# One 128-partition transfer for each piece of the upper channels, on the way in and out, and a new order for the weight loads and the work on them

## What was changed

A piece of the upper channels is loaded by one transfer with a rearranged source (two halves x 64 channels) into 128 partitions, instead of two transfers of 64 partitions. The upper channels of a pair of tiles are stored by one such transfer too, from SyncE for even pairs and from ScalarE for odd ones. ScalarE loads its table of functions first, and holds back the transfer of the prologue's weights until piece 1 of x has landed, and that of the scan's weights until piece 7 has. VectorE's small operations on the weights move from before the statistics to behind them. In the recurrence, `make_t1` waits for `r_ready` first and for the product of h second, where it was the other way round.

```diff
--- before.py
+++ after.py
@@ -59,6 +59,7 @@
 
     x_px = x.rearrange("c h w -> c (h w)")
     out_px = out.rearrange("c h w -> c (h w)")
+    out_halves = out_px[P:C, :].rearrange("c (k q) -> k c q", k=2)
     (w_at, w_size), (p_at, p_size) = weight_columns(C)
 
     ctx = ExitStack()
@@ -246,17 +247,17 @@
                 if kind == "low":
                     sp.dma_start(x_low[:, px], x_px[0:P, px]).then_inc(piece_loaded[i], 16)
                 else:
-                    for k in range(2):
-                        there = slice(k * HALF + px.start, k * HALF + px.stop)
-                        sp.dma_start(x_high[HALVES[k], px], x_px[P:C, there]).then_inc(piece_loaded[i], 16)
+                    halves = x_px[P:C, :].rearrange("c (k q) -> k c q", k=2)
+                    sp.dma_start(x_high[:, px], halves[:, :, px]).then_inc(piece_loaded[i], 16)
 
             for i, pair in enumerate(pair_order):
                 px = slice(pair * TILE, (pair + 1) * TILE)
                 sp.wait_ge(x_finished, 3 * i + 1)
                 sp.dma_start(out_px[0:P, px], x_low[:, px]).then_inc(stored, 16)
-                sp.wait_ge(x_finished, 3 * i + 3)
-                sp.dma_start(out_px[P:C, px], tile_of(x_high, pair)[LOW]).then_inc(stored, 16)
-            sp.wait_ge(stored, 4 * PAIRS * 16)
+                if i % 2 == 0:
+                    sp.wait_ge(x_finished, 3 * i + 3)
+                    sp.dma_start(out_halves[:, :, px], tile_of(x_high, pair)).then_inc(stored, 16)
+            sp.wait_ge(stored, 3 * PAIRS * 16)
 
         @block.gpsimd
         def _(pool):
@@ -316,9 +317,13 @@
 
         @block.scalar
         def _(act):
+            act.preload_act_table(ACT.Sigmoid)
+
+
+            act.wait_ge(piece_loaded[1], 16)
             act.dma_start(pro, prologue_weights).then_inc(w_loaded, 16)
+            act.wait_ge(piece_loaded[7], 16)
             act.dma_start(wts[:, :], weights).then_inc(w_loaded, 16)
-            act.preload_act_table(ACT.Sigmoid)
             act.wait_ge(bias_step, 1)
             b_in = w_at["b_ih"][0] + 2
             for k in (1, 3):
@@ -391,11 +396,12 @@
             for i, pair in enumerate(pair_order):
                 tile = TILES - 1 - pair
                 px = slice(tile * TILE, (tile + 1) * TILE)
-                there = slice(HALF + pair * TILE, HALF + (pair + 1) * TILE)
                 act.wait_ge(x_finished, 3 * i + 2)
                 act.dma_start(out_px[0:P, px], x_low[:, px]).then_inc(stored, 16)
-                act.wait_ge(x_finished, 3 * i + 3)
-                act.dma_start(out_px[P:C, there], tile_of(x_high, pair)[HIGH]).then_inc(stored, 16)
+                if i % 2 == 1:
+                    there = slice(pair * TILE, (pair + 1) * TILE)
+                    act.wait_ge(x_finished, 3 * i + 3)
+                    act.dma_start(out_halves[:, :, there], tile_of(x_high, pair)).then_inc(stored, 16)
 
         @block.tensor
         def _(pe):
@@ -617,20 +623,8 @@
             for c in range(2):
                 dve.memset(h[:, c, 1, :], 0.0).then_inc(h_zeroed, 1)
 
-            dve.wait_ge(w_loaded, 32)
-            dve.tensor_tensor(bz[:, :], b_ih[:, 1:2], b_hh[:, 1:2], ALU.add).then_inc(w_ready, 1)
-            dve.tensor_scalar(wo[:, :, :], wo[:, :, :], 0.25, None, ALU.mult).then_inc(w_ready, 1)
-            for lanes in HALVES:
-                dve.tensor_scalar(wr_minus[lanes, :], wh[lanes, 0, lanes], -1.0, None, ALU.mult).then_inc(w_ready, 1)
-
-
-            dve.memset(br[:, :], 0.0).then_inc(br_step, 1)
-            dve.wait_ge(br_step, 1)
-            dve.tensor_scalar(br[:, :], br[:, :], b_ih[:, 0:1], b_hh[:, 0:1], ALU.add, ALU.add).then_inc(br_step, 1)
-
-
             for i, (kind, first, n) in enumerate(pieces()):
-                dve.wait_ge(piece_loaded[i], 16 if kind == "low" else 32)
+                dve.wait_ge(piece_loaded[i], 16)
                 for m in range(first, first + n):
                     at, src = (m, x_low) if kind == "low" else (TILES + m, x_high)
                     dve.bn_stats(bn[:, at, :], tile_of(src, m)).then_inc(bn_done, 1)
@@ -676,6 +670,17 @@
             stat(dve.tensor_tensor(bseq[:, :], stat_ps[:, 16:17], weight("bi"), ALU.add))
             after(STATS)
 
+            dve.wait_ge(w_loaded, 32)
+            dve.tensor_tensor(bz[:, :], b_ih[:, 1:2], b_hh[:, 1:2], ALU.add).then_inc(w_ready, 1)
+            dve.tensor_scalar(wo[:, :, :], wo[:, :, :], 0.25, None, ALU.mult).then_inc(w_ready, 1)
+            for lanes in HALVES:
+                dve.tensor_scalar(wr_minus[lanes, :], wh[lanes, 0, lanes], -1.0, None, ALU.mult).then_inc(w_ready, 1)
+
+
+            dve.memset(br[:, :], 0.0).then_inc(br_step, 1)
+            dve.wait_ge(br_step, 1)
+            dve.tensor_scalar(br[:, :], br[:, :], b_ih[:, 0:1], b_hh[:, 0:1], ALU.add, ALU.add).then_inc(br_step, 1)
+
 
             for pair in range(1, PAIRS, 2):
                 for back in range(2):
@@ -685,11 +690,11 @@
 
             def make_t1(t, c):
 
+                dve.wait_ge(r_ready[c], t + 1)
                 if t == 0:
                     dve.wait_ge(n_has_x[c], 2)
                 else:
                     dve.wait_ge(pre_n[c], t)
-                dve.wait_ge(r_ready[c], t + 1)
                 dve.tensor_tensor(t1_sb[:, c, :], hn_ps[c][:, 0:N], r[:, c, :], ALU.mult).then_inc(t1_ready[c], 1)
 
             def make_t2(t, c):
```

## What the kernel has to compute

```python
def step(h, xg):                      # one GRU step, N = 128 lines at a time, hidden size 64
    xr, xz, xn = split(xg, 3); hr, hz, hn = split(h @ W_hh.T + b_hh, 3)
    r, z = sigmoid(xr + hr), sigmoid(xz + hz)
    n = tanh(xn + r * hn)
    return (1.0 - z) * n + z * h

v = group_norm(x, groups=32)          # x: (8, 192, 128, 128) f32; mean and variance over 6 channels x 128 x 128
# four scans of 128 steps: to the right, to the left, down, up
# each: seq = v @ Wi.T + bi (192 -> 64), GRU along the line, hs @ Wo.T + bo (64 -> 192)
return x + (right + down + left + up) / 4.0
```

## Baseline

| what | us |
|---|---|
| median of 3 runs (lowest to highest) | 465.79 (458.83 to 467.71) |
| the profiled execution: its time / its span on the slowest core | 461.42 / 459.6 |
| spans of the 8 cores in it | 453.1 to 459.6 |
| loading x, statistics taken by VectorE until | 63.1 |
| first projection of TensorE starts | 69.7 |
| projection ends, recurrence begins | about 102 |
| first product of the last stage | 419.8 |
| last addition of VectorE ends | 452.05 |

### One profiled run, no edit

The page is one execution under the profiler, slowest core; times in us unless marked ns, Lnnn a source line. Parts: engine busy times, 40 slices in busy tenths (PEclk is TensorE's granted clock), DMA queues, the critical chain, the costliest instruction groups (busy, mean ns, idle before and its releaser), DMA issues.

```text
span 459.6 us, 19388 instructions; the slowest of 8 cores (453.1 to 459.6 us)
## 1 busy us (share of the span) xinstructions
PE 388.0 (84%) x8122; PEld 290.2 (63%) x8122; DVE 339.6 (74%) x1159; ACT 266.8 (58%) x1043; POOL 235.3 (51%) x533
## 2 busy tenths in 40 slices
PE   0000099989999999999999899999999999998993
PEld 0000093228888888888887688888888888875551
DVE  0544773338888888888888788888888888886993
ACT  1000002338888888888887788888888888870000
POOL 1100005005777777777776677777777777772000
PEclk9999999999999999999999999999999999999998
DMA  8999900000000000000000000000000000004998
GB/s 206 202 223 220 337 8 1 0 0 5 4 3 4 5 3 4 4 3 4 4 3 4 4 4 5 3 4 4 4 4 4 3 4 4 3 4 134 342 338 285
DMA packets 9951, 27.55 MB, mean 60 GB/s; under 512 B 1544, under 2 KB 1544, under 8 KB 8584
## 3 DMA queue, kind: packets, MB, share of 16 engines
q1 hardware_dynamic: 5808, 18.88, 15.3%
q10 hardware_dynamic: 4056, 7.45, 5.0%
HBM read 13.73 MB, written 12.58 MB: 57 GB/s over the span
## 4 chain that ended last, share of the span: by engine, by line
DVE 46%; ACT 16%; PE 15%; issue 7%; DVEq 0%; POOL 0%
DVE bank L698 17%; DVE t_sb L693 17%; ACT n_gate L372 16%; DVE u L709 11%; PE bank L598 7%; PE bank L440 3%; PE bank L445 3%; DVE x_low L724 0%; PE bank L417 0%; DVE seq_rows L684 0%; DVE seq_cols L684 0%; DVEq L65 0%; PE bank L478 0%; ACT h_turned L377 0%; POOL h L300 0%
## 5 line engine op out<-in xcount | busy, mean ns | idle before, releaser
L300 POOL TENSOR_TENSOR h<-v,u 128x128 f32<-128x128 f32 x256 | 116.6, 455 | 111.0 <-DVE u L709 111.0
L522 PE MATMUL bank<-h,wts 64*64 64x128 f32 x2024 | 166.0, 282 | 0.1
L522 PEld LDWEIGHTS bank<-h,wts 64*64 64x64 f32 x2024 | 104.3, 132 | 46.2 <-POOL h L300 46.2
L306 POOL TENSOR_TENSOR hsum<-hsum,h 128x128 f32<-128x128 f32 x256 | 118.7, 464 | 0.1
L709 DVE SCALAR_TENSOR_TENSOR u<-bank,n_gate 128x128 f32<-128x128 f32 x256 | 74.7, 292 | 39.8 <-ACT n_gate L372 39.6
L516 PE MATMUL bank<-u,wr_minus 64*64 64x128 f32 x1012 | 102.4, 279 | 0.0
L372 ACT ACTIVATE n_gate<-bank 128x128 f32<-128x128 f32 x256 | 71.1, 278 | 47.5 <-DVE bank L698 47.5
L522 PE MATMUL bank<-v,wts 64*64 64x128 f32 x1012 | 97.5, 269 | 0.0
L368 ACT ACTIVATE bank<-bank,bz 128x128 f32<-128x128 f32 x256 | 84.9, 332 | 0.5 <-PE bank L522 0.5
L698 DVE TENSOR_TENSOR bank<-bank,t_sb 128x128 f32<-128x128 f32 x256 | 76.7, 300 | 8.8
L693 DVE TENSOR_TENSOR t_sb<-bank,r 128x128 f32<-128x128 f32 x256 | 74.7, 292 | 3.2 <-ACT r L361 1.3
(11 more groups left out here) (74 smaller groups left out, 588.3 us busy)
## 6 DMA issues: line engine op xcount, KB each, us to landing
x_low<-x SPq DMA_DIRECT2D x6, 1024.0 KB, 41.4
x_high<-x SPq DMA_DIRECT2D x8, 512.0 KB, 28.0
out<-x_low SPq DMA_DIRECT2D x16, 256.0 KB, 4.2
out<-x_low ACTq DMA_DIRECT2D x16, 256.0 KB, 4.4
out<-x_high SPq DMA_DIRECT2D x16, 128.0 KB, 3.7
out<-x_high ACTq DMA_DIRECT2D x16, 128.0 KB, 4.3
x_low<-x SPq DMA_DIRECT2D x3, 512.0 KB, 13.5
hsum<-prologue_weights ACTq DMA_DIRECT2D x1, 576.0 KB, 7.6
```

Of the source, the lines that this page charges most:

```text
L300: pool.tensor_tensor(h[:, c, t % 2, :], v[:, c, :], u[:, c, :], ALU.subtract).then_inc(h_made_or_added, 1)
L306: pool.tensor_tensor(px, px, lanes_of(h[:, c, t % 2, :], c), ALU.add).then_inc(h_made_or_added, 1)
L522: last = pe.matmul(ps[lanes, 0:N], wh[lanes, gate, lanes], what[lanes], start=False, stop=True, skip_group_check=True)
```

## Expected

The prediction took the load to be bound by DMA: 16.4 us from four merged upper pieces and 2 to 4 us from an even stream, less the late weights' cost, made 465.8 less about 18: 447 us, range 439 to 457.

## On the chip

Run time went up by 28.4%.

With the change the kernel takes 591.82 us (median of 4 runs, 590.88 to 592.68) against 464.33 us before: the ratio is 1.2841, 95% interval 1.274 to 1.2943. It is slower by about 127 us. The ratio is the mean over two pairs of executions taken side by side (with 458.83 and 462.87 us before), as the other two of the kernel before lie over 1.5% above its fastest; over all four pairs it would be 1.276. The profiled execution has a span of 589.0 us on its slowest core, and all eight cores lie between 584.1 and 589.0.

A forecast was written before the change was run, and what follows sets the result against it.

The forecast's parts named there:

- The load is bound by DMA, and the upper channels on 64 partitions are its slow part: Load: VectorE idles 2.7 to 3.0 us per four tiles; lower channels near 340 GB/s, upper ones 150 to 200.
- If one transfer of 128 partitions runs at 340 too, each upper piece saves 4.1 us: Load: at 340 GB/s, four merged upper pieces save 16.4 us together; everything behind the statistics moves forward 15 to 20 us.
- The stores gain little, a microsecond either way: Last stage: already 338 to 347 GB/s at full DMA share; one 256 KB last store may cost or give a microsecond.
- The late weights and the swapped waits: Weights might delay GpSimd's bias chain and the root of the variance a few microseconds; waits in `make_t1` within 1 us.
- The strongest way to the other side: Load: slow source rows or shared memory keep 10.26 us a pair of pieces, late weights add 2 us: 467 us; no own chance.
- The sum: Whole kernel: 465.8 less about 18 gives 447 us, range 439 to 457.

## Review

### Why the prediction was wrong

The forecast was 447 us, range 439 to 457, with 0.87 for faster by over 2% and 0.02 for slower; measured were 591.82 us. The main cause of the outcome is the order of the dimensions on the DRAM side of the merged transfers: with the halves outermost they run on 2 of 16 DMA engines, at 54 GB/s. With nothing changed but that order (64 channels outermost, the same bytes and row lengths, though each channel then lies on another partition) the kernel took 453.97 us. In the profiled executions the load accounts for 56.1 us of the loss, the stores for 66.5 and a small operation of VectorE for 6.75.

- **"The load is bound by DMA, and the upper channels on 64 partitions are its slow part."** Right in its direction. With 64 channels outermost and the upper pieces merged on 128 partitions, the load ran at 330 GB/s between 12 and 30 us, where the kernel that differs only in having two transfers of 64 partitions instead (469.21 us in all) ran at 224 with the same full DMA share; the statistics were done at 49.87 us instead of 63.40. That is 13.5 us, less than the 15 to 20 forecast. The waits of 2.7 to 3.0 us ahead of each group of tiles, from which the prediction started, are 1.5 to 3.0 us in the trace.
- **"If one transfer of 128 partitions runs at 340 too, each upper piece saves 4.1 us."** This step failed. It took the number of partitions as all that matters and did not look at how the source is walked. The merged piece ran at 53 GB/s and a DMA share of 0.13. By an estimate, the two engines that carry it each hold half of every upper piece, 4 x 0.52 MB, and 1/16 of the lower channels and of the weights (8.4 and 1.15 MB): 2.7 MB; at the 26.7 GB/s of one engine that is 101 us, and the last upper piece landed at 106.95 us. The end of the statistics moved from 63.09 to 119.23 us, +56.1 us, instead of forward by 15 to 20. The Trainium skill, page "DMA: Bandwidth & Descriptors", section "Rules for kernel authors", says that an outermost dimension of fewer than 16 confines a transfer to at most so many engines. The shares measured with 2, 4, 8 and 64 outermost agree: 0.13, 0.23, 0.52, 0.94.
- **"The stores gain little, a microsecond either way."** This term failed too, for the same reason. It holds for stores from 128 partitions that use all engines (39.55 us for the last stage with channels outermost, 40.48 before), but in the change the last stage took 106.99 us, +66.5. By the same estimate each of the two engines carries half of 16 upper stores of 0.26 MB and 1/16 of the lower channels, 2.6 MB; at 26.7 GB/s that is 98 us. With only the load put back to two transfers the kernel still took 534.13 us.
- **The move of the small operations** was given no price of its own. It cost 6.75 us between statistics and first store, and 6.5 us with the merged transfers put back to two of 64 partitions. The scaling of `wo`, 0.40 us before, started 0.05 us after GpSimd's memset of `hsum` (6.93 us) and took 7.09, and the evictions of the projection and TensorE waited behind it. Done some 6 us earlier, in a gap ahead of the memset, it took 0.35 us and the kernel 447.1 instead of 453.97 us. The Trainium skill, page "SBUF — State Buffer", section "SBUF: two separate sides", says that VectorE in a two-port mode and GpSimd hold a shared pair of ports exclusively, by whole instructions; the scaling, which started second and ended 0.2 us after the memset, agrees with that, while the evictions from PSUM took 0.75 us beside the same memset in the kernel before. The runs show that the scaling is slow only beside the memset; that it is this lock, and not another thing the two share, no run here shows.
- **The late weights and the swapped waits** cost nothing visible, where up to a few microseconds were allowed for them: with both transfers put back the statistics were done at 63.40 us (63.09 before). With channels outermost and the small operations moved ahead of the memset, the way from statistics to first store took 356.57 us (356.03 before). GpSimd's root of the variance still waited for VectorE, not for the bias chain.
- **The strongest way to the other side** was put at 467 us: a rate that stays as it was. That a larger transfer could use fewer engines, and run at 53 GB/s where the load had moved 220, was in no branch. The range therefore had no room for it. (The sum is also loose by a little: 465.8 less 18 is 447.8.)

The figure of 447 us was in the end measured (447.1), for a kernel with another order of dimensions and another place for the small operations. That does not speak for the forecast of this change, and the near match is in part chance: in the profiled executions the span of that kernel is 14.5 us shorter than before, 14.4 of it from the load, where the sum had about 18. That version lays the upper channels out by channel and half in turn, which the projections here do not read; a kernel with that layout and the right output was not tried.

### What to carry to other kernels

Before merging transfers, write down both access patterns and look at the outermost dimension of each: 128 partitions on the SBUF side do not help if the DRAM side starts with a dimension of 2. In a profile, a DMA share near 2/16 with a queue full of work is the sign, and an issue that takes 25 us is another. Before moving a small VectorE operation, look at what GpSimd does at the new place: a scaling within SBUF of 0.35 to 0.40 us took 7.09 us next to a GpSimd memset.

### What the runs showed of the hardware that was not expected

- A slow transfer on few engines holds back what is queued behind it on the other engines too. The lower piece right behind a merged upper one was there when VectorE came to it, but SyncE's issue of the next lower one took 25.18 us, and from 20 to 30 us only 2 of 16 engines' worth of work was under way. In the last stage SyncE took 11.01 us to issue two stores of the lower channels, where one took 1.95 us at most before. By the estimates above the two engines would take 101 and 98 us for their own share anyway, so this queueing adds little here.
- More engines did not bring more in proportion. 1 MB to 128 partitions in rows of 8 KB ran at 54 GB/s with an outermost length of 2, 61 with 4, 122 with 8, and 389 with 64 in a stretch of 2 us. A packet of 8 KB took 0.31 us with 2 engines, 0.48 and 0.56 with 4 and 8. The Trainium skill, page "SBUF — State Buffer", section "Door 1: The DMA port swizzle", says that partitions 32 apart share a DMA port and those 64 apart do not. If each engine fills one block of adjacent partitions, and all advance in step, the four engines of an outermost length of 4 would meet on 2 ports and the eight of a length of 8 on 4. That fits these two rates and the longer packets. But by the same working 16 engines would meet on 8 ports, and the piece with 64 outermost ran at 389 GB/s, so its rows must be dealt out in another way for this to hold; no run here separates it from other causes. By the same section 64 partitions from 0 or 64 reach 8 of 16 ports, which is in line with the 150 to 240 GB/s, at full DMA share, in the slices that were read as upper pieces before.
- The granted clock of TensorE averaged 0.85 between 130 and 140 us after the change, where TensorE had idled for 5.4 us behind the slow scaling; its next eight products took 3.68 us, where eight take 1.94 (the granted clock is 0.52 from 140 to 144 us, the lower of its two levels, 1.2 GHz). The clock thus adds 1.7 us in these eight, which is part of the 6.75 us.
